# Attention heads with the next head's V projection spread through the current head's scores, and one score buffer in PSUM in place of two

## The chip, the cores and the metric

The kernel runs on one Trainium2 chip, on all 8 cores, each working on one sequence of the batch of 8. The metric is the device time of the slowest core in microseconds (us), lower is better. The engines of a core are named as in the profile: PE is TensorE's matmuls, PEld its weight loads, DVE is VectorE, ACT is ScalarE, POOL is GpSimd and SP is SyncE, which here only issues DMAs. Every core does the same program on its own sequence.

## What is computed

One layer in two halves on x of shape 8 x 2048 x 1024. The first half is a state-space block (projection, short convolution, a scan over 2048 steps with 16 states per channel, gate, projection), the second an attention block with mixtures of experts for V and for the output, then a feed-forward block. The changed part is the attention of the second half:

```python
def _moe_attn(x, Wq, Wk, Wv, Wo, Wsel_v, Wsel_o):       # H=16 heads, P=64, E=8 experts, D=1024
    q = _rope(jnp.einsum('bsd,hdp->bhsp', x, Wq))
    k = _rope(jnp.einsum('bsd,hdp->bhsp', x, Wk))
    gv = _gate(x, Wsel_v)
    v = jnp.einsum('bsd,bhse,hedp->bhsp', x, gv, Wv)
    att = jax.nn.softmax(jnp.einsum('bhsp,bhtp->bhst', q, k) / np.sqrt(P), axis=-1)
    o = jnp.einsum('bhst,bhtp->bhsp', att, v)
    go = _gate(x, Wsel_o)
    return jnp.einsum('bhsp,bhse,hepd->bsd', o, go, Wo)
```

For one head, V needs a product of all 2048 tokens with 8 experts x 64 columns (512 columns, contraction 1024), then a gated sum over the 8 experts.

## The kernel before

The program is one long sequence of stages, each with its own instruction block for every engine, tied by semaphores: `wge(engine, name, value)` makes an engine wait until a semaphore has the value, `inc` raises one when an instruction ends, and `dma(engine, name, out, in)` issues a DMA that raises one by 16 when it lands. Each engine takes its instructions strictly in the written order. The stage of interest is the heads stage, lines 1181 to 1391. Ahead of it all q and k are already computed and normed in SBUF (`xc_a`); behind it comes the output projection (its matmuls are line 1519), which starts when all heads are done.

For each of 16 heads `h`:

- **Loads.** POOL loads the head's V weights in two halves of 512 KB, `wvG[0]` and `wvG[1]`, in `wv_dma`. As both buffers together hold one head, `wv_dma(h+1)` waits until the last V matmul of head `h`. In POOL's queue `wv_dma(h+2)` stands behind the four `rlb` broadcasts of head `h`. SP waits for the last matmul of head `h-1` and then issues eight DMAs (`src_q`, `mhat`, `src_k`, on semaphore `hq`), which put the head's rows of q and k into `qT_aug` and `kT_aug`, one buffer each; behind them stand the four spills `o_spill(h-1)` of the head before.
- **V projection** (PE line 1300): 16 token tiles `st` of 8 matmuls of 128x512 each, into two PSUM buffers in `psF2`. DVE multiplies each tile by the gates (line 1372, `vgt`) and sums over the experts (line 1377, into `v_aug`).
- **Scores and softmax**, in four query chunks `qc` of 512: eight groups `grp` of two score matmuls (line 1314) into `psF1`, whose 2048 columns are two slots of 1024; ACT takes the exponential of a slot into `attT` (line 1339). A group waits for the exponential two groups back.
- **AV product** (line 1327): 16 matmuls after the eighth exponential of the chunk, with the row sums in row 64, into a half of `psF2`. Then ACT forms 1/sum in three small instructions on `lrow` (lines 1351 to 1355), and only then goes on to the exponentials of the next chunk; POOL broadcasts `lrow` into `rlb`; DVE multiplies (line 1388) into `ost2`, of which there are two, and SP spills `ost2` to `d_osp`.

PE's order is all 16 V tiles of the head, then the four chunks. The V tiles and the AV product share `psF2`, so the first V tile of the next head waits for the DVE product of the last chunk:

```python
for st in range(16):
    if h + st > 0:
        if st < 2:
            wge(t, "gv2", G2_V0 + GV_H * h)
```

and the spill of chunk `u` must have landed before chunk `u+2` may write its `ost2` (`wge(v, "os0" ..., OSP_TICK[u - 2])`).

## Time and profile before

| | us |
|---|---|
| median of 2 timed runs | 8076.92 (8053.67 to 8100.18) |
| profiled execution, its own time | 8038.43 |
| its span on the slowest core (core 7) | 8036.6 |
| spans of the 8 cores | 8011.4 to 8036.6 |

In the page of the profile a line of a group gives the source line, the engine, the operation, output<-inputs, the shapes and the count, then busy time in us and mean ns of one, then the idle time of the engine just before these instructions with what ended it. The chain of work that ended last is followed backwards from the end. PEclk, the granted clock of TensorE, is 1.00 at 2.4 GHz and 0.50 at 1.2 GHz.

### The profile page before, as it was taken

How to read it: one execution, taken by the hardware profiler on the slowest of the kernel's cores; microseconds unless marked ns; L12 is line 12 of the kernel's file. 1: busy time of each engine (PE TensorE's matmuls, PEld its weight loads, DVE VectorE, ACT ScalarE, POOL GpSimd, SP SyncE). 2: the span in 40 equal slices, each digit the busy share in tenths (PEclk: the TensorE clock that was granted, in tenths of full speed). 3: DMA queues.
4: the chain of work that ended last, by engine and by line, in shares of the span. 5: the costliest groups of instructions: out<-in, count | busy, mean ns of one | idle time of the engine just before them, and what ended most of it. 6: DMA issues, size and time to landing. Idle time of an engine off the chain costs nothing.

```text
span 8036.6 us, 45481 instructions; the slowest of 8 cores (8011.4 to 8036.6 us)
## 1 busy us (share of the span) xinstructions
PE 2897.7 (36%) x11136; PEld 1112.0 (14%) x11136; DVE 3912.7 (49%) x5725; ACT 1958.8 (24%) x2902; POOL 338.8 (4%) x639
## 2 busy tenths in 40 slices
PE   6200011000200011001613777777775636647272
PEld 3000000000000000000301222222222212223131
DVE  6189954998199945997131222222222343331414
ACT  4132312332132212222312333333331000021212
POOL 0100010000100010000100000000000000000000
PEclk9655556555655556555756777777776867778686
DMA  2600044000800053001395111111111111111211
GB/s 66 45 8 0 0 44 46 0 0 7 84 0 0 0 47 44 0 0 16 86 110 66 19 19 21 21 17 21 21 16 49 52 44 46 53 54 63 73 63 49
DMA packets 112654, 275.76 MB, mean 34 GB/s; under 512 B 19144, under 2 KB 39624, under 8 KB 111116
## 3 DMA queue, kind: packets, MB, share of 16 engines
q0 software_dynamic: 69200, 178.17, 16.9%
q1 hardware_dynamic: 33980, 77.91, 3.3%
q10 hardware_dynamic: 9216, 16.78, 0.6%
q8 instruction: 96, 1.57, 0.1%
q14 instruction: 162, 1.33, 0.1%
HBM read 339.04 MB, written 63.51 MB: 50 GB/s over the span
## 4 chain that ended last, share of the span: by engine, by line
DVE 34%; PE 29%; issue 11%; another core or an unknown queue 8%; ACT 7%; DMA 7%; SPq 1%; DVEq 1%; ACTq 0%; POOL 0%; POOLq 0%
DVE h_band L715 16%; PE psF L1300 6%; PE psF L1519 6%; PE psF L1327 5%; ACT attT L1339 4%; DVE h_band L727 4%; PE psF L1718 3%; PE psF L1730 3%; PE psF L1314 2%; DVE h_band L736 2%; DVE xc_a L1571 2%; DMA wzD<-winp_z 1%; PE psF L908 1%; PE psF L1500 1%
## 5 line engine op out<-in xcount | busy, mean ns | idle before, releaser
L715 DVE TENSOR_TENSOR_SCAN h_band<-daD,hcol,dxD 128x512 f16<-128x512 f32 x1024 | 1302.4, 1277 | 2.3
L626 ACT ACTIVATE daD<-dtD,c_A 128x512 f32<-128x512 f32 x1024 | 732.3, 721 | 1828.8 <-DVE h_band L715 1818.7
L593 PE MATMUL psA<-woD,xc_a 128*128 128x512 bf16 x256 | 70.7, 401 | 2762.0 <-DVE xc_a L765 2727.9
L1339 ACT ACTIVATE attT<-psF 128x1024 bf16<-128x1024 f32 x512 | 497.6, 1022 | 637.0 <-PE psF L1314 632.5
L1388 DVE TENSOR_TENSOR ost<-psF,rlbG 64x512 bf16<-64x512 f32 x64 | 42.4, 680 | 1136.1 <-DMA o_sp<-ost 522.5
L1300 PE MATMUL psF<-wvG,act_a 128*128 128x512 bf16 x2048 | 493.8, 396 | 175.5 <-DVE ost L1388 147.0
L1519 PE MATMUL psF<-xc_a 128*128 128x512 bf16 x2048 | 474.9, 397 | 30.7 <-DVE xc_a L1571 30.7
L1314 PE MATMUL psF<-qT_aug,kT_aug 65*128 65x512 bf16 x1024 | 385.1, 483 | 206.8 <-ACT attT L1339 204.1
L710 DVE TENSOR_TENSOR dxD<-uD,bb_sb 128x512 bf16<-128x512 bf16 x960 | 408.0, 425 | 95.6 <-DVE h_band L715 2.8
L1327 PE MATMUL psF<-attT,v_aug 128*65 128x512 bf16 x1024 | 383.2, 557 | 88.2 <-ACT attT L1339 88.2
L593 PEld LDWEIGHTS psA<-woD,xc_a 128*128 128x128 bf16 x256 | 22.4, 100 | 2806.6 <-issue 2790.7
L727 DVE TENSOR_TENSOR h_band<-h_band,cb_sb 128x512 f16<-128x512 f16 x1024 | 349.3, 419 | 6.7
L1718 PE MATMUL psF<-act_a,xc_a 128*128 128x512 bf16 x1024 | 244.4, 403 | 250.2 <-DMA xc_a<-w2b 250.1
L578 PE MATMUL psA<-act_a,wzD 128*128 128x512 bf16 x512 | 133.4, 410 | 555.0 <-DMA wzD<-winp_z 551.7
L1584 DVE TENSOR_TENSOR attn_acc<-attn_acc,psF 128x1024 f32<-128x1024 f32 x112 | 136.8, 1221 | 303.9 <-PE psF L1519 303.9
L1571 DVE TENSOR_TENSOR xc_a<-xc_a,psF 128x1024 bf16<-128x1024 bf16 x128 | 156.2, 1220 | 231.4 <-PE psF L1500 231.4
L1300 PEld LDWEIGHTS psF<-wvG,act_a 128*128 128x128 bf16 x2048 | 191.0, 100 | 478.1 <-issue 308.6
L1372 DVE TENSOR_TENSOR vgt<-psF,gv_tm 128x512 bf16<-128x512 f32 x256 | 177.1, 692 | 160.4 <-PE psF L1300 159.6
L1500 PE MATMUL psF<-xc_a,c_p 2*128 2x512 bf16 x256 | 115.8, 547 | 370.6 <-DVE xc_a L1571 240.7
L1875 DVE TENSOR_TENSOR attn_acc<-attn_acc,psF 128x1024 f32<-128x1024 f32 x48 | 58.6, 1221 | 391.0 <-PE psF L1730 391.0
L1519 PEld LDWEIGHTS psF<-xc_a 128*128 128x128 bf16 x2048 | 206.5, 101 | 305.7 <-issue 85.7
L697 DVE TENSOR_TENSOR uD<-dtD,xc_a 128x512 bf16<-128x512 f32 x64 | 44.3, 692 | 406.4 <-ACT dtD L620 400.2
(218 smaller groups left out, 3785.3 us busy)
## 6 DMA issues: line engine op xcount, KB each, us to landing
xc_a<-wob POOLq DMA_DIRECT2D x128, 256.0 KB, 4.6
wzD<-winp_z POOLq DMA_DIRECT2D x64, 256.0 KB, 3.8
woD<-woutT POOLq DMA_DIRECT2D x64, 256.0 KB, 4.8
wob<-wo POOLq DMA_DIRECT2D x1, 16384.0 KB, 305.7
wvG<-wv POOLq DMA_DIRECT2D x32, 512.0 KB, 6.0
xc_a<-w1b POOLq DMA_DIRECT2D x64, 256.0 KB, 6.3
xc_a<-w2b ACTq DMA_DIRECT2D x64, 256.0 KB, 7.8
xreD<-xin SPq DMA_DIRECT2D x16, 512.0 KB, 27.7
```

The lines of the kernel that those rows point to most:

```text
L626: inc(s.activation(daD[n % 2][:], dt[:], AF.Exp, scale=c_A[:, dc * NN + n: dc * NN + n + 1]), "da")
L710: fdx[n + 1] = inc(v.tensor_tensor(dxD[(n + 1) % 2][:], uD[:], bb_sb[:, (n + 1) * TW:(n + 2) * TW], op=OP.mult), "vf")
L715: last = v.tensor_tensor_scan(h_band[:, n * TW:(n + 1) * TW], daD[n % 2][:], dxD[n % 2][:], hcol[:, dc * NN + n: dc * NN + n + 1], op0=OP. ...
L727: fg[n] = inc(v.tensor_tensor(h_band[:, n * TW:(n + 1) * TW], h_band[:, n * TW:(n + 1) * TW], cb_sb[:, n * TW:(n + 1) * TW], op=OP.mult), ...
L1300: last = t.matmul(ps, srcT(k)[:, st * 128:(st + 1) * 128], wvG[(2 * h + k // 4) % 2][:, (k % 4) * 512:(k % 4 + 1) * 512], start=(k == 0), ...
L1314: last = t.matmul(psF1[:, slot + ti * 512: slot + (ti + 1) * 512], kT_aug[0:65, tt * 128:(tt + 1) * 128], qT_aug[0:65, qc * QCW:(qc + 1) * ...
L1327: last = t.matmul(po, v_aug[:, tt * 66: tt * 66 + 65], attT[:, tt * 512:(tt + 1) * 512], start=(tt == 0), stop=(tt == 15))
L1339: inc(s.activation(attT[:, (2 * grp) * 512:(2 * grp + 2) * 512], psF1[:, slot:slot + 1024], AF.Exp, scale=0.125), "gs")
L1519: last = t.matmul(ps[:, hf * 512:(hf + 1) * 512], o2sl(ui)[:, st8 * 128:(st8 + 1) * 128], wosl(u % 8)[:, hf * 512:(hf + 1) * 512], start=( ...
L1571: inc(v.tensor_tensor(o2sl(ui)[:, :], ostack[:, :], psF2[:], op=OP.mult), "ov")
L1718: last = t.matmul(ps, w1sl(m)[:, k * 128:(k + 1) * 128], ln0T(k)[:, cs:cs + 512], start=(k == 0), stop=(k == 7))
L1730: last = t.matmul(ps[:, hf * 512:(hf + 1) * 512], hidsl(m)[:, stl * 128:(stl + 1) * 128], w2sl(m)[:, hf * 512:(hf + 1) * 512], start=(m == ...
```

## The change

- PE, DVE and the semaphore counts follow one written list, `G_OPS`. It begins with the 16 V tiles of head 0. Then for each head `h` come its 36 units (four chunks of eight score groups and one AV product), and among them the 16 V tiles of head `h+1`: two ahead of the first score group, then one ahead of groups 2, 4 and 6 and ahead of the AV product of chunk 0; the same four places in chunks 1 and 2; and ahead of groups 2 and 4 in chunk 3. The last head has no V tiles in it.
- `v_aug` is doubled, one half for even heads and one for odd ones.
- The V tiles take the upper half of `psF1` (two buffers of 512 columns); the scores have the lower half, one slot of 1024 columns. A score group waits for the exponential one group back. `psF2` is left to the AV product, which waits for the DVE product two chunks back.
- `ost2` is four buffers with four semaphores, in place of two.
- The first V tile of a head waits for its weights (`fw0`, `fw1`); the first score group of a head waits for q and k (`hq`). The queues of POOL and SP keep their order of DMAs.

The core of the diff (removed lines are left out of the tensor and the vector block, whose old text is above):

```diff
-    v_aug = sbh("v_aug", [128, 16 * 66], BF16)
+    v_aug = sbh("v_aug", [128, 2 * 16 * 66], BF16)
     attT = sbh("attT", [128, 16 * 512], BF16)
     wvG = [sbh(f"wvG{i}", [128, 4 * 512], BF16) for i in range(2)]
-    ost2 = [sbh(f"ost2_{i}", [64, 512], BF16) for i in range(2)]
+    ost2 = [sbh(f"ost2_{i}", [64, 512], BF16) for i in range(4)]
...
+    G_OPS = []
+    for _st in range(16):
+        G_OPS.append(("v", 0, _st, 0))
+    for _h in range(16):
+        _vq = list(range(16)) if _h + 1 < 16 else []
+        _units = [(qc, grp) for qc in range(4) for grp in range(9)]
+        _issued = 0
+        for _j, (_qc, _grp) in enumerate(_units):
+            _tgt = min(16, ((_j + 1) * 16) // 36 + 2)
+            while _vq and _issued < _tgt:
+                G_OPS.append(("v", _h + 1, _vq.pop(0), 0))
+                _issued += 1
+            if _grp < 8:
+                G_OPS.append(("sc", _h, _qc, _grp))
+            else:
+                G_OPS.append(("av", _h, _qc, 0))
+        for _st in _vq:
+            G_OPS.append(("v", _h + 1, _st, 0))
...
-                    wge(gp, "gt", gtv((g - 2) // 2, 15))
+                    wge(gp, "gt", VT_TICK[(g - 2) // 2][15])
...
-                wge(sync, "gv2", G2_V0 + gvo(h, qc))
-                OSP_TICK[u] = dma(sync, "os0" if u % 2 == 0 else "os1",
+                wge(sync, "gv2", GVO[h][qc])
+                OSP_TICK[u] = dma(sync, f"os{u % 4}",
                                   d_osp[h, :, qc * QCW:(qc + 1) * QCW],
-                                  ost2[u % 2][:])
+                                  ost2[u % 4][:])
...
+        hq_done = [False] * 16
+
+        for op in G_OPS:
+            if op[0] == "v":
+                hh, st = op[1], op[2]
+                if st == 0:
+                    wge(t, "fw0", QG_WV2[hh][0])
+                    wge(t, "fw1", QG_WV2[hh][1])
+                if st >= 2:
+                    wge(t, "gv2", GVG[hh][st - 2])
+                elif hh >= 1:
+                    wge(t, "gv2", GVG[hh - 1][14 + st])
+                ps = psF1[:, 1024 + (st % 2) * 512: 1024 + (st % 2) * 512 + 512]
                 for k in range(8):
                     last = t.matmul(ps, srcT(k)[:, st * 128:(st + 1) * 128],
+                                    wvG[(2 * hh + k // 4) % 2][:, (k % 4) * 512:(k % 4 + 1) * 512],
                                     start=(k == 0), stop=(k == 7))
+                tick = inc(last, "gt")
+                assert tick == VT_TICK[hh][st]
+            elif op[0] == "sc":
+                h, qc, grp = op[1], op[2], op[3]
+                if not hq_done[h]:
+                    wge(t, "hq", HQ_TICK[h])
+                    hq_done[h] = True
+                gq = 8 * qc + grp
+                if h + gq > 0:
+                    wge(t, "gs", G2_S0 + GS_H * h + gq)
+                for ti in range(2):
+                    tt = grp * 2 + ti
+                    last = t.matmul(psF1[:, ti * 512:(ti + 1) * 512],
+                                    kT_aug[0:65, tt * 128:(tt + 1) * 128],
+                                    qT_aug[0:65, qc * QCW:(qc + 1) * QCW],
+                                    start=True, stop=True)
+                tick = inc(last, "gt")
+                assert tick == SCT_TICK[h][qc][grp]
+            else:
+                h, qc = op[1], op[2]
                 wge(t, "gs", G2_S0 + GS_H * h + 8 * (qc + 1))
+                wge(t, "gv2", GVG[h][15])
                 if qc >= 2:
+                    wge(t, "gv2", GVO[h][qc - 2])
+                elif h >= 1:
+                    wge(t, "gv2", GVO[h - 1][qc + 2])
                 po = bass.AP(psF2[:].tensor, psF2[:].offset + (qc % 2) * 512,
                              [[psF2[:].ap[0][0], 65], [1, QCW]])
+                vb = (h % 2) * 1056
                 for tt in range(16):
+                    last = t.matmul(po, v_aug[:, vb + tt * 66: vb + tt * 66 + 65],
                                     attT[:, tt * 512:(tt + 1) * 512],
                                     start=(tt == 0), stop=(tt == 15))
+                tick = inc(last, "gt")
+                assert tick == AVT_TICK[h][qc]
 
...
-                    wge(s, "gt", G2_T0 + gtsc(h, qc, grp))
-                    slot = (grp % 2) * 1024
+                    wge(s, "gt", SCT_TICK[h][qc][grp])
                     inc(s.activation(attT[:, (2 * grp) * 512:(2 * grp + 2) * 512],
-                                     psF1[:, slot:slot + 1024], AF.Exp,
+                                     psF1[:, 0:1024], AF.Exp,
                                      scale=0.125), "gs")
-                wge(s, "gt", G2_T0 + gtav(h, qc))
+                wge(s, "gt", AVT_TICK[h][qc])
...
+        for op in G_OPS:
+            if op[0] == "sc":
+                continue
+            if op[0] == "v":
+                hh, st = op[1], op[2]
+                wge(v, "gt", VT_TICK[hh][st])
+                if hh >= 2 and st == 0:
+                    wge(v, "gt", AVT_TICK[hh - 2][3])
+                if hh + st > 0:
                     wge(v, "gv2", vgr[0])
+                ps = psF1[:, 1024 + (st % 2) * 512: 1024 + (st % 2) * 512 + 512]
+                gvap = bass.AP(gv_tm[:].tensor, gv_tm[:].offset + st * 128 + hh * 8,
                                [gv_tm[:].ap[0], [0, 64], [1, 8]])
                 vg = vgt[:]
                 f1 = inc(v.tensor_tensor(vg.rearrange("p (a e) -> p a e", e=8),
                                          ps.rearrange("p (a e) -> p a e", e=8),
                                          gvap, op=OP.mult), "vf")
                 wge(v, "vf", f1)
+                vb = (hh % 2) * 1056
                 with nc.allow_low_precision(reason="8-term expert sum, fp32 internal"):
+                    tick = inc(v.tensor_reduce(
+                        v_aug[:, vb + st * 66: vb + st * 66 + 64],
+                        vg.rearrange("p (a e) -> p a e", e=8),
+                        axis=AX.X, op=OP.add), "gv2")
+                    vgr[0] = tick
+                assert tick == GVG[hh][st]
+            else:
+                h, qc = op[1], op[2]
                 u = h * NQC + qc
+                wge(v, "gt", AVT_TICK[h][qc])
                 wge(v, "oq0" if u % 2 == 0 else "oq1", OQ_TICK[h][qc])
+                if u >= 4:
+                    wge(v, f"os{u % 4}", OSP_TICK[u - 4])
                 po64 = bass.AP(psF2[:].tensor, psF2[:].offset + (qc % 2) * 512,
                                [[psF2[:].ap[0][0], 64], [1, QCW]])
+                tick = inc(v.tensor_tensor(ost2[u % 4][:], po64, rlb[u % 2][:],
+                                           op=OP.mult), "gv2")
+                assert tick == GVO[h][qc]
```

## Rows read from the trace of the kernel before

**Rows 1.** The page: the span, and the chain that ended last by engine.

```profile
span 8036.6 us, 45481 instructions; the slowest of 8 cores (8011.4 to 8036.6 us)
...
DVE 34%; PE 29%; issue 11%; another core or an unknown queue 8%; ACT 7%; DMA 7%; SPq 1%; DVEq 1%; ACTq 0%; POOL 0%; POOLq 0%
```

**Rows 2.** The chain in order of time, longest pieces (start us, us, what), heads stage.

```profile
4364.67 5.01 PE psF L1300 x16
...
5115.24 5.18 PE psF L1300 x16
5155.54 5.53 PE psF L1327 x16
...
5205.53 6.12 PE psF L1327 x16
...
5221.86 8.19 PE psF L1300 x24
...
6062.45 6.04 PE psF L1327 x16
```

**Rows 3.** Groups of instructions of the heads stage, 4358 to 6084 us, by line.

```profile
L1339 ACT ACTIVATE attT<-psF 128x1024 bf16<-128x1024 f32 x512 | 497.6, 1022 | 637.0 <-PE psF L1314 632.5 <-issue 0.4
L1300 PE MATMUL psF<-wvG,act_a 128*128 128x512 bf16 x2048 | 493.8, 396 | 175.5 <-DVE ost L1388 147.0 <-DMA kT_aug<-xc_a 18.3 <-DVE v_aug L1377 2.1
```

**Rows 4.** Timeline of head 7: its V stage, its last chunk's end, queues.

```profile
5105.83 1.77 SPq L212 DMA_DIRECT2D qT_aug<-xc_a  x3
...
5108.53 0.52 POOL L212 DMA_DIRECT2D rlbG<-lrow  x1 [16.45 <-ACT lrow L1355]
5110.27 5.37 SPq L212 DMA_DIRECT2D o_sp<-ost  x4
5113.81 1.28 DVE L1388 TENSOR_TENSOR ost<-psF,rlbG 64x512 bf16<-64x512 f32 x2 [34.47 <-DMA o_sp<-ost]
...
5115.24 31.01 PE L1300 MATMUL psF<-wvG,act_a 128*128 128x512 bf16 x128 [9.48 <-DVE ost L1388]
...
5146.81 1.11 POOL L212 DMA_DIRECT2D wvG<-wv  x2 [37.76 <-PE psF L1314]
```

**Rows 5.** The chain inside head 7: V tiles at full clock, score groups at half.

```profile
5120.49 3.61 PE psF L1300 x16
5124.10 0.08 issue
...
5150.91 1.03 ACT attT L1339
...
5152.07 1.02 PE psF L1314 x2
...
5153.18 1.02 ACT attT L1339
```

**Rows 6.** Timeline of the second chunk of head 7: end of AV, lrow, exponentials, scores.

```profile
5161.20 0.58 ACT L1351 CAST lrow<-psF 1x512 bf16<-1x512 f32 x1 [5.91 <-PE psF L1327]
...
5163.24 3.79 ACT L1339 ACTIVATE attT<-psF 128x1024 bf16<-128x1024 f32 x4
...
5165.33 0.59 PE L1314 MATMUL psF<-qT_aug,kT_aug 65*128 65x512 bf16 x2 [0.32 <-ACT attT L1339]
...
5167.80 0.68 DVE L1388 TENSOR_TENSOR ost<-psF,rlbG 64x512 bf16<-64x512 f32 x1 [19.89 <-DMA rlbG<-lrow]
...
5171.85 5.89 PE L1327 MATMUL psF<-attT,v_aug 128*65 128x512 bf16 x16 [1.38 <-ACT attT L1339]
```

**Rows 7.** Windows of head 7 (stretch, length, busy us of each engine with counts, PEclk, DMA share, GB/s).

```profile
5119.00:5146.00 27.00, 26.47 (x119) 10.48 (x118) 20.36 (x30) 0.00 (x0) 0.00 (x0) 1.00 0.00 1
5162.00:5166.00 4.00, 1.18 (x4) 0.26 (x4) 0.00 (x0) 3.88 (x5) 0.54 (x1) 1.00 0.40 16
5167.00:5171.70 4.70, 3.12 (x7) 0.41 (x6) 0.68 (x1) 3.92 (x5) 0.00 (x0) 0.50 0.00 0
```

**Rows 8.** The instructions on tile wvG: time from DMA issue to landing.

```profile
DMA to landing us min/median/max: 5.0/6.0/9.3
```

More of the change, by code:

```diff
@@ L1195, in _build @@
     QCW, NQC = 512, 4
-    GT_H = 16 + NQC * 9
     GS_H = NQC * 8
-    GV_H = 16 + NQC
-    gtv = lambda h, st: GT_H * h + st + 1
-    gtsc = lambda h, qc, grp: GT_H * h + 16 + 9 * qc + grp + 1
-    gtav = lambda h, qc: GT_H * h + 16 + 9 * qc + 9
-    gvg = lambda h, st: GV_H * h + st + 1
-    gvo = lambda h, qc: GV_H * h + 16 + qc + 1
-    gli = lambda h, qc: NQC * h + qc + 1
+    gli = lambda h, qc: NQC * h + qc + 1
+    G_OPS = []
[16 more added lines that the diff above has]
+            G_OPS.append(("v", _h + 1, _st, 0))
+    VT_TICK = [[0] * 16 for _ in range(16)]
+    SCT_TICK = [[[0] * 8 for _ in range(4)] for _ in range(16)]
+    AVT_TICK = [[0] * 4 for _ in range(16)]
+    GVG = [[0] * 16 for _ in range(16)]
+    GVO = [[0] * 4 for _ in range(16)]
+    _tk, _vk = cnt["gt"], cnt["gv2"]
+    for _op in G_OPS:
+        _tk += 1
+        if _op[0] == "v":
+            VT_TICK[_op[1]][_op[2]] = _tk
+        elif _op[0] == "sc":
+            SCT_TICK[_op[1]][_op[2]][_op[3]] = _tk
+        else:
+            AVT_TICK[_op[1]][_op[2]] = _tk
+    for _op in G_OPS:
+        if _op[0] == "v":
+            _vk += 1
+            GVG[_op[1]][_op[2]] = _vk
+        elif _op[0] == "av":
+            _vk += 1
+            GVO[_op[1]][_op[2]] = _vk
     QG_WV = [0] * 16
@@ L1280, in _ @@
         v.memset(kT_aug[64:65, :], 1.0)
-        inc(v.memset(v_aug[:].rearrange("p (t c) -> p t c", c=66)[:, :, 64:65], 1.0),
-            "v")
+        v.memset(v_aug[:, 0:1056].rearrange("p (t c) -> p t c", c=66)[:, :, 64:65],
+                 1.0)
+        inc(v.memset(v_aug[:, 1056:2112].rearrange("p (t c) -> p t c",
+                                                   c=66)[:, :, 64:65], 1.0), "v")
     G_ONES_V = cnt["v"]
@@ L1300, in _ @@
                     last = t.matmul(ps, srcT(k)[:, st * 128:(st + 1) * 128],
-                                    wvG[(2 * h + k // 4) % 2][:, (k % 4) * 512:(k % 4 + 1) * 512],
+                                    wvG[(2 * hh + k // 4) % 2][:, (k % 4) * 512:(k % 4 + 1) * 512],
                                     start=(k == 0), stop=(k == 7))
-                inc(last, "gt")
-            for qc in range(NQC):
-                for grp in range(8):
-                    gq = 8 * qc + grp
-                    if gq >= 2:
-                        wge(t, "gs", G2_S0 + GS_H * h + gq - 1)
-                    elif h >= 1:
-                        wge(t, "gs", G2_S0 + GS_H * h - 1 + gq)
-                    slot = (grp % 2) * 1024
-                    for ti in range(2):
-                        tt = grp * 2 + ti
-                        last = t.matmul(psF1[:, slot + ti * 512: slot + (ti + 1) * 512],
-                                        kT_aug[0:65, tt * 128:(tt + 1) * 128],
-                                        qT_aug[0:65, qc * QCW:(qc + 1) * QCW],
-                                        start=True, stop=True)
-                    inc(last, "gt")
+                tick = inc(last, "gt")
@@ L1326, in _ @@
                 for tt in range(16):
-                    last = t.matmul(po, v_aug[:, tt * 66: tt * 66 + 65],
+                    last = t.matmul(po, v_aug[:, vb + tt * 66: vb + tt * 66 + 65],
                                     attT[:, tt * 512:(tt + 1) * 512],
                                     start=(tt == 0), stop=(tt == 15))
-                inc(last, "gt")
+                tick = inc(last, "gt")
+                assert tick == AVT_TICK[h][qc]
     @block.scalar
@@ L1427, in _ @@
                 if gk == 0:
-                    wge(gp, "gt", GT_H * 16)
+                    wge(gp, "gt", AVT_TICK[15][3])
                 if gk >= 8:
@@ L1452, in _ @@
     def _(sync):
-        wge(sync, "gt", GT_H * 16)
+        wge(sync, "gt", AVT_TICK[15][3])
         wge(sync, "v", GVO_DONE)
@@ L1457, in _ @@
         wge(sync, "oq1", cnt["oq1"])
-        wge(sync, "os0", cnt["os0"])
-        wge(sync, "os1", cnt["os1"])
+        for osn in ("os0", "os1", "os2", "os3"):
+            wge(sync, osn, cnt[osn])
         dma(sync, "hq2", g1b[:], repl_ap(d_lng1, D))
```

39 lines of the change are left out of this document (4 added, 35 removed).

## The prediction

> **What bounds the kernel now.** I read the page first, for where the end of the kernel hangs: DVE has 34% of the chain and PE 29% [rows 1]. DVE's share lies in the scan of the first half, which the change doesn't touch. The chain in order of time then shows the heads stage. Its first V matmul starts at 4364.67 and its last AV product ends at 6062.45 + 6.04 = 6068.5, so the stage takes 1703.8 us, 106.5 us a head [rows 2]. A head has four parts, which follow one another on the path:
>
> - The V projection, 31.0 us on PE [rows 4].
> - Between two AV starts lie (5205.53 - 5155.54) / 3 = 16.7 us, so a chunk costs 16.7 us [rows 2]. In it ACT's eight exponentials stand end to end, PE mostly waits for them, then ACT waits for the AV product, then come `lrow`'s three small instructions.
> - The head's end. The last AV product ends at 5105.8, when SP's q and k loads start, and the first V matmul of the next head starts at 5115.24, 9.4 us later. DVE's product waited for a spill, which waited in SP's queue behind the loads [rows 4].
>
> Neither engine is full: ACT exponentials are 498 us of the 1704 and stood idle for 632 waiting for PE, above all through the V projections, where ACT has nothing to do [rows 3]. That idle time is what the interleaving can use: 31.0 us a head, and most of the 9.4. The budget of a head is thus 106.5 = 31 + 9.4 + 4 x 16.5.
>
> **Durations.** One V tile of eight matmuls at full clock: 16 matmuls with the pause behind them take 3.61 + 0.08, so 1.85 us a tile; twice the clock period gives 3.4 us at half [rows 5]. The 31 us stretch of V has a granted clock of 1.00 [rows 7]. AV, 16 matmuls, would be 3.7 us at full clock by the same row; it takes 5.9 now, as it starts at half clock [rows 6]. From the start of an exponential to the start of the matmuls that wait for it: 5152.07 - 5150.91 = 1.16 us. From the start of a score pair to that of its exponential at half clock: 5153.18 - 5152.07 = 1.11 [rows 5]; at full clock the pair takes 0.59 in place of 1.02 [rows 5, 6], so 0.68. The pair keeps PE for about 0.43 at full clock and 0.85 at half, by the matmul period of the V row.
>
> **The change part by part.**
>
> *One score slot.* Today ACT's next scores are ready when an exponential ends. With one slot each group pays the whole circle: 1.16 + 0.68 = 1.84 us at full clock and 2.27 at half, where an exponential back to back needs 3.79 / 4 = 0.95 [rows 6]. Where a V tile stands between, it lies beside the exponential but is longer: a pair of groups is exponential 1.16, scores 0.43, V tile 1.85, scores to exponential 0.68, together 4.12 us at full clock; at half 1.16 + 0.85 + 3.4 + 1.11 = 6.5.
>
> The Trainium skill (Perfetto Trace Analysis, section Matmuls) tells the kernel's author to rotate independent matmul groups through different PSUM banks, so that emptying one group overlaps with the next group's matmuls. It speaks against this part of the change. Without V tiles between them, the groups would lose 1.84 - 0.95 = 0.9 us each by the rows named above, 29 us over a head's 32; the V tiles take that place, so the trace can't say by itself how much of the rule's loss is left.
>
> *A chunk with four V tiles (chunks 0, 1, 2).* From its first exponential: three pairs, 12.4; then 1.16 + 0.43 + 1.85 = 3.4; then AV 3.7: 19.5 us at full clock. All at half clock: 19.5 + 5.4 and an AV that recovers as now, 6.0: 31 us. Ahead of the first exponential come `lrow`'s instructions, 5163.24 - 5161.1 = 2.15 us after AV, as now [rows 6].
>
> *Chunk 3 with two V tiles.* Two pairs 8.2, three circles of 1.84 = 5.5, last exponential 1.3, AV 3.7: 18.7 us at full clock.
>
> *The clock.* The rows show a full clock through dense V [rows 7], also through the 4 us behind an AV in which PE worked 1.18 us, and half clock in the score groups right behind that [rows 7]. So each chunk's fall comes from the PE pause while ACT does `lrow` and the first exponential. That pause stays: first score pair, then nothing for 2.15 + 1.16 less 0.43 = 2.9 us. Behind it the scores now alternate with V tiles, at full clock 2.7 us of PE work in 4.12. No row shows the clock in such a mixture; it lies between the dense V row, which keeps it, and the score row, which doesn't regain it at 3.12 us in 4.7. Bounds: nothing, or 31 - 19.5 = 11.5 us a chunk. I take a value nearer the dense row, as a V tile with the scores around it at half clock is 5.1 us without a pause, and cold V tiles do regain the clock in the V rows (16 matmuls in 5.2 where half clock throughout would be 6.8) [rows 2]: a loss of 2.0 us in chunks 1 and 2 each, none in chunk 0, which follows V tiles directly. In chunk 3 the groups behind the last V tile are as sparse as now: 2.0 again, 1.0 for slower scores and 2.2 to 2.4 for AV, 5.4 in all.
>
> *Head boundary.* The four `ost2` buffers remove the wait of DVE for the spill, and `psF2` no longer ties V to it. But PE's list has two V tiles of head h+2 right behind the last AV of head h, and they need `wv_dma(h+2)`. That stands in POOL's queue behind `rlb`, which waits for `lrow`: POOL issues `rlb` at 5108.53, 2.7 us after the AV, for 0.52; the two 512 KB loads are issued by +4.4 [rows 4], and land 6.0 us after issue in the median, 9.3 at most [rows 8]. They share the engines with SP's q and k loads, issued at the same time. The median alone gives 4.4 - 0.6 + 6.0 = 9.8 or a little over, the longest landing 13; I take V's start 11 us after the AV, where it is 9.4 now. Today the same load is issued at 5146.81, at the end of V, with a whole head to land [rows 4]. Then two cold V tiles: 5.2 us, or 6.5 where the chain has 24 slow matmuls in 8.19 [rows 2]; 5.6. Then scores 0.7. First exponential at +17.3.
>
> *DVE, ACT, SP.* DVE now takes two V instructions of 20.4 / 15 = 1.4 us a tile [rows 7] between its products. A product waits for `rlb` until 6.7 us after AV [rows 6] and holds the next V tile's sums by some 3 us; PE has a second V buffer and the next tile comes about 4 us later, so it costs nothing; with one buffer it would be 3 us a chunk. The spills, now four deep, landed a head ago. `hq` (q, k) lands before the weights. `v_aug` doubled costs one more memset of well under 1 us.
>
> **The sum.** A head: 17.3 + 19.5 = 36.8 for chunk 0; chunks 1 and 2 each 2.15 + 19.5 + 2.0 = 23.65; chunk 3 2.15 + 18.7 + 5.4 = 26.3: 110.4 us, against 106.5. The 31 us of V and the 9.4 of the boundary are gone as such, and come back as 17.3 at the boundary and 7 to 10 us more in each chunk.
>
> At the ends: V of head 0 no longer waits for q and k, whose load released it [rows 3], and starts some 3.5 us earlier, at 4361 (an estimate); 31.0 of V; then V of head 1 waits for its load, which can be issued only now, 1.1 + 6.0 = 7.1; V tiles and scores 6.3: first exponential at 4405.5. Head 0: + 19.5 + 47.3 + 26.3 = 4498.6. Fourteen heads of 110.4: 6044. Head 15 has no V: loads 7.8 and scores 0.7; each chunk seven circles of 2.27, 1.3, AV 6.0: 23.2; four of them and three times 2.15: 107.7. End 6152, against 6068.5: 84 us later. Behind it nothing changes. The profiled execution, 8038.4, would become 8122; it lies 38 us under the median of the timed runs, to which I add the same 84: 8077 + 84 = 8161 us.
>
> **Rivals.**
>
> *The clock holds (faster, or rather no slower).* If V tiles keep PE at full clock through every chunk, all 2.0s and the 5.4 go: 9.4 a head, 141 in 15 heads, and the end is 57 us earlier: 8020. With the boundary bound by q and k (7.8) in place of the weights, 3.2 x 15 = 48 less: 7972. The Trainium skill (Perfetto Trace Analysis, Optimization Strategy) says that interleaving regimes with different busiest engines may improve performance; this would be that case. For it: dense V never loses the clock. Against it: the pause behind each AV is still there. It decides, in sign, once the losses to the clock are under 9.4 - 5.6 = 3.8 us a head. More than 2% faster (7915) would need 105 us beyond 8020: some further 7 us a head, for which I see no source but both together and a little more.
>
> *The clock is lost in the mixture (slower).* All chunks at half clock add 11.5 in chunk 0, 9.5 in 1 and 2, 3 in chunk 3: 33.5 a head, 500 us: 8660. It passes 2% slower (8238) when 15% of that happens, 5 us a head; a slow chunk in three would do. For it: the score rows stay at half clock with PE at work two thirds of the time. Against: V tiles are dense.
>
> *All cores dense at once.* The Trainium skill (TensorE: Matmul & The Clock Gate, Part 1) states that a die with three or more cores in dense matmuls is held to 13/16 of the clock. By the dense row, a V tile would go from 1.85 to about 2.2, some 8 us a head and 8280 in all. All eight cores run this stage, and in the slowest one's dense V the granted clock is 1.00 [rows 7], so I give it little.
>
> **How the numbers follow.** The forecast, within 8080 to 8238: 0.51, and it is the likeliest case, 8161. The clock holds: 0.18. Lost in the mixture for over 5 us a head, or weights later than 13 us: 0.25. The 13/16 clock: 0.02. Faster by over 2%: 0.04. A measurement of this kernel tells about 2% from no change. So faster 0.04, within 2% 0.69, slower 0.27. The range takes in the held clock's 8020 and reaches into the lost clock, to a third of it: 8000 to 8340.
>
> **What would show it.** In the trace of after: V tiles of head h+2 start about 11 us after the last AV, released by the weights' DMA; ACT's exponentials are 1.84 to 2.3 us apart without a V tile and 4.1 a pair with one; chunks are 21 to 24 us apart; PEclk is 1.00 in most of chunks 0 to 2 and 0.5 in the last third of chunk 3; the wait of DVE for `o_sp` is gone. I am wrong if the boundary is under 8 us, if the chunks are over 26 us apart, or if the stage is under 1700 us.

## The result, and the profile after

| | before | after |
|---|---|---|
| median of the timed runs, us | 8057.8 (10 runs) | 8255.3 (11 runs) |
| ratio after/before, 95% interval | | 1.0236 (1.021 to 1.0263) |
| span of the profiled execution, slowest core | 8036.6 | 8271.0 |
| heads stage, first V matmul to last AV, mean of 8 cores | 1699.9 | 1867.9 |
| heads stage, fastest and slowest core | 1695 to 1704 | 1847 to 1909 |

The change makes the kernel 2.4% slower, 190 to 200 us. All ratios and core times leave out slow executions: those in which one die took over 1% longer than the other at a lower granted clock, and those over 1.5% above the fastest. Nearly all of the loss lies in the heads stage, which got 168 us longer in the mean over the cores and 205 us on its slowest core (core 0). On cores 4 to 7 the span grew by 166 us, and 161 of them are the stage. Cores 0 to 3 are longer outside the stage too, by about 25 us ahead of it on cores 0 and 1 and about 40 behind it on cores 2 and 3. There the granted clock is 0.81 for 330 us on the former and for 216 and 245 on the latter, a level that the trace of the kernel before doesn't have anywhere. The page after, its span, its chain, and then the groups of the stage (4350 to 6260 us on core 1, whose span is the longest), with busy time, mean ns of one, and idle time before with its releasers:

```profile
span 8271.0 us, 45544 instructions; the slowest of 8 cores (8178.9 to 8271.0 us)
...
DVE 33%; PE 31%; issue 10%; DMA 9%; another core or an unknown queue 8%; ACT 7%; DVEq 1%; ACTq 1%; SPq 0%; POOL 0%; POOLq 0%
```

```profile
L1337 PE MATMUL psF<-wvG,act_a 128*128 128x512 bf16 x2048 | 621.7, 461 | 238.1 <-DMA wvG<-wv 237.9
L1382 ACT ACTIVATE attT<-psF 128x1024 bf16<-128x1024 f32 x507 | 519.7, 1025 | 861.7 <-PE psF L1352 860.5
L1352 PE MATMUL psF<-qT_aug,kT_aug 65*128 65x512 bf16 x1014 | 373.0, 456 | 442.6 <-ACT attT L1382 433.9 <-DMA kT_aug<-xc_a 8.7
L1370 PE MATMUL psF<-attT,v_aug 128*65 128x512 bf16 x1008 | 268.0, 427 | 27.2 <-ACT attT L1382 27.1
```

and the score groups of the kernel before, in the same form:

```profile
L1314 PE MATMUL psF<-qT_aug,kT_aug 65*128 65x512 bf16 x1024 | 385.1, 483 | 206.8 <-ACT attT L1339 204.1
```

Beside this and [rows 3] the groups say what happened. The exponentials' idle time, which the change set out to use, has grown from 637 to 862 us. PE waited 434 us for exponentials before score groups, where it waited 204; that is the one slot. PE waited 238 us for `wvG`, a wait that was not among the releasers of [rows 3] at all. DVE's wait for the spill is gone: the V tiles no longer name `ost`. And a V matmul takes 461 ns in the mean where it took 396, so more of them now run at half clock. (Line 1337 after is line 1300 before, 1352 is 1314, 1370 is 1327, 1382 is 1339.)

The chain in order of time (start us, us, what), the longest pieces of one head, and the stage's first and last:

```profile
4389.77 18.39 PE psF L1337 x64
...
4877.45 11.87 DMA wvG<-wv
4889.56 5.19 PE psF L1337 x16
4910.84 3.47 PE psF L1370 x16
...
4941.22 3.47 PE psF L1370 x16
...
4966.44 3.47 PE psF L1370 x16
4990.62 5.88 PE psF L1370 x16
5000.34 10.26 DMA wvG<-wv
...
6272.48 4.96 PE psF L1370 x16
```

The reader sees three things. A DMA of 9 to 12.5 us stands in the chain at nearly every head boundary. AV products now take 3.5 us, as PE comes to them at full clock, except that of chunk 3, 5.9 as before [rows 6]. And the distances between them differ: 30.4 us for chunk 1 of this head, 25.2 for chunk 2, 24.2 for chunk 3. In another head the same chunk 1 took 21.2.

For all that follows I cut each head at its AV products, and took the mean over heads 1 to 14 and over the 8 cores. "Pause" is the time from the end of a head's last AV to the next V matmul; chunk 0 is counted from that AV's end to the end of its own, so it holds the pause, and in the kernels that keep V ahead of the scores the V projection too. The forecast row is the prediction's. The stage is the mean of the 8 cores of one profiled execution each. In four of them two cores have a granted clock of 0.81 for 150 to 245 us of the stage (cores 6 and 7 in "before, one slot", cores 4 and 5 in "before, four ost2" and in "two slots, weights early", cores 2 and 3 in "and DVE's order"); they took 13 to 35 us longer than the others, and the means contain it. Times in us.

| kernel | pause | chunk 0 | chunk 1 | chunk 2 | chunk 3 | head | stage | ratio to before |
|---|---|---|---|---|---|---|---|---|
| before | 9.9 | 56.0 | 16.8 | 16.9 | 17.0 | 106.7 | 1700 | |
| forecast for after | 11.0 | 36.8 | 23.6 | 23.6 | 26.3 | 110.4 | 1791 | 1.010 |
| after | 15.1 | 40.3 | 25.4 | 24.1 | 26.0 | 115.6 | 1868 | 1.0236 (1.0210 to 1.0263) |
| weights early | 0.0 | 31.6 | 23.0 | 24.3 | 26.1 | 105.0 | 1718 | 1.001 (0.997 to 1.005) |
| pause filled | 15.0 | 40.2 | 21.2 | 21.2 | 23.3 | 105.9 | 1723 | 1.017 (1.002 to 1.031) |
| both of these | 0.0 | 31.8 | 21.2 | 21.2 | 23.3 | 97.5 | 1606 | 0.988 (0.982 to 0.993) |
| two slots | 15.1 | 34.9 | 17.4 | 17.4 | 17.0 | 86.7 | 1401 | 0.964 (0.954 to 0.974) |
| two slots, weights early | 0.0 | 25.7 | 18.5 | 17.5 | 16.9 | 78.6 | 1288 | 0.948 (0.943 to 0.953) |
| and q, k double | 0.0 | 24.2 | 17.6 | 17.5 | 16.5 | 75.9 | 1241 | 0.942 (0.937 to 0.947) |
| and DVE's order | 0.0 | 17.8 | 15.7 | 15.8 | 16.9 | 66.2 | 1104 | 0.920 (0.912 to 0.927) |
| before, one slot | 9.9 | 64.8 | 24.2 | 24.2 | 24.0 | 137.2 | 2186 | 1.06 (one run) |
| before, four ost2 | 8.6 | 55.3 | 16.8 | 17.0 | 17.0 | 106.0 | 1689 | 0.999 (0.996 to 1.002) |

### The profile page after: what moved, and what is told of

It is laid out like the page before. It is cut to its first block, busy times and chain, and to the rows that moved or that the text cites. A ratio compares the mean times of both kernels' runs of the same rounds, so it can differ in the third digit from the quotient of the medians.

```text
span 8271.0 us, 45544 instructions; the slowest of 8 cores (8178.9 to 8271.0 us)
## 1 busy us (share of the span) xinstructions
PE 2892.7 (35%) x11136; PEld 1146.1 (14%) x11136; DVE 3911.3 (47%) x5726; ACT 1989.2 (24%) x2902; POOL 339.5 (4%) x639
## 4 chain that ended last, share of the span: by engine, by line
DVE 33%; PE 31%; issue 10%; DMA 9%; another core or an unknown queue 8%; ACT 7%; DVEq 1%; ACTq 1%; SPq 0%; POOL 0%; POOLq 0%
DVE h_band L715 15%; PE psF L1337 7%; PE psF L1571 6%; DVE h_band L727 4%; PE psF L1352 4%; ACT attT L1382 4%; PE psF L1370 3%; PE psF L1770 3%; PE psF L1782 3%; DMA wvG<-wv 2%; DVE h_band L736 2%; PE psF L908 2%; DVE xc_a L1623 2%; DMA wzD<-winp_z 1%
## 5 line engine op out<-in xcount | busy, mean ns | idle before, releaser
L1382 ACT ACTIVATE attT<-psF 128x1024 bf16<-128x1024 f32 x512 | 524.8, 1025 | 868.0 <-PE psF L1352 866.8
L1337 PE MATMUL psF<-wvG,act_a 128*128 128x512 bf16 x2048 | 621.7, 461 | 238.1 <-DMA wvG<-wv 237.9
L578 PE MATMUL psA<-act_a,wzD 128*128 128x512 bf16 x512 | 150.2, 452 | 542.8 <-DMA wzD<-winp_z 535.9
L1337 PEld LDWEIGHTS psF<-wvG,act_a 128*128 128x128 bf16 x2048 | 233.0, 115 | 593.9 <-issue 446.7
L1370 PE MATMUL psF<-attT,v_aug 128*65 128x512 bf16 x1024 | 273.0, 427 | 28.6 <-ACT attT L1382 28.6
```

Of the source, the lines that this page charges most:

```text
L1337: last = t.matmul(ps, srcT(k)[:, st * 128:(st + 1) * 128], wvG[(2 * hh + k // 4) % 2][:, (k % 4) * 512:(k % 4 + 1) * 512], start=(k == 0), ...
L1370: last = t.matmul(po, v_aug[:, vb + tt * 66: vb + tt * 66 + 65], attT[:, tt * 512:(tt + 1) * 512], start=(tt == 0), stop=(tt == 15))
L1382: inc(s.activation(attT[:, (2 * grp) * 512:(2 * grp + 2) * 512], psF1[:, 0:1024], AF.Exp, scale=0.125), "gs")
```

## The experiments

**Theory after the result.** Three losses outweigh the hidden V projection: the weights of head h+2 come late at the boundary; the single slot makes each group pay a round trip between PE and ACT; and PE, thinned by that, loses its clock in the chunks by a varying amount. The rivals were that the clock alone is the loss, whatever the slots; that the long chunks come from V tiles that wait for DVE; and that ACT bounds a chunk anyway, so that a slot costs nothing.

### Weights early

```diff
             for qc in range(NQC):
                 u = h * NQC + qc
+                if qc == 3 and h + 2 < 16:
+                    wv_dma(h + 2)
                 wge(gp, "gl", gli(h, qc))
...
-            if h + 2 < 16:
-                wv_dma(h + 2)
```

> The changed kernel with one edit: in POOL's queue the two weight loads of head h+2 stand ahead of the rlb broadcast of chunk 3, not behind it; they then wait for the last V tile alone, which ends about 10 us before the last AV. Theory (the boundary is bound by the weights' queue place): V tiles of head h+2 start right behind the AV, at full clock, and the first score group waits for q and k alone; the first exponential comes about 9 to 10 us after the last AV in place of 21, so 11 us a head and 150 to 165 us in all: about 8095. Rival (the clock is the loss, the boundary only where it shows): the pause moves to q and k and the clock losses in the chunks grow; under 60 us.

Measured: ratio 1.001, the stage 150 us shorter than after. The pause is gone. First the boundary in the changed kernel, the chain in order of time:

```profile
4651.09 0.51 POOL rlbG L212
4651.60 0.56 POOL wvG L212
4652.16 11.10 DMA wvG<-wv
4663.50 1.87 PE psF L1337 x4
```

Then the timeline of PE in the experiment, at a boundary, with the idle time and its releaser in brackets:

```profile
5030.52 5.87 PE L1370 MATMUL psF<-attT,v_aug 128*65 128x512 bf16 x16 [1.48 <-ACT attT L1382]
5036.23 3.62 PE L1337 MATMUL psF<-wvG,act_a 128*128 128x512 bf16 x16
5044.60 1.01 PE L1352 MATMUL psF<-qT_aug,kT_aug 65*128 65x512 bf16 x2 [4.75 <-DMA kT_aug<-xc_a]
```

The two V tiles stand right behind the AV, at full clock, 3.6 us in place of 4.9 to 6.6. Then PE waits for k, 8.2 us after the AV. The time from issue of a weight load to its landing, as the instructions on tile `wvG` show it, changed as well, first after, then the experiment:

```profile
DMA to landing us min/median/max: 5.0/9.5/12.5
```

```profile
DMA to landing us min/median/max: 5.0/6.5/9.4
```

With the edit the two halves of a head's load fly without the q and k loads, in the last groups of chunk 3; in the changed kernel they fly together with the q and k loads, with the spills behind them, and one takes 9.5 us in the median in place of the 6.0 of [rows 8]. PE waits for both halves, so the second one counts. In the medians over the 8 cores it landed 7.1 us after its issue before, 11.1 after, and 7.1 again in the experiment. The theory's 150 to 165 us and its 8095 are met (150 us of stage, 8075.5 for the profiled execution). The rival said under 60 us and larger clock losses; chunks 1 to 3 together went from 75.5 to 73.4, not up. So the boundary cost 10.6 us a head, 8.7 in chunk 0 and most of the rest in chunk 1, which got through at full clock 70 times of 112 in place of 23. It is as much as separates the changed kernel from the kernel before.

### Pause filled

```diff
                 tick = inc(last, "gt")
                 assert tick == SCT_TICK[h][qc][grp]
+                if grp == 0 and qc >= 1:
+                    if qc >= 2:
+                        wge(t, "gv2", GVO[h][qc - 2])
+                    elif h >= 1:
+                        wge(t, "gv2", GVO[h - 1][qc + 2])
+                    for _f in range(12):
+                        t.matmul(psF2[:, (qc % 2) * 512:(qc % 2) * 512 + 512],
+                                 srcT(0)[:, 0:128], srcT(0)[:, 0:512],
+                                 start=True, stop=True)
```

> The changed kernel with 12 matmuls of 128x512 more behind the first score group of chunks 1, 2 and 3, into the idle half of psF2, whose result nothing reads: they fill PE's pause while ACT does lrow and the first exponential. They add work and take no wait away. Theory (the pause behind an AV drops the clock, and chunks then run at half clock for one or several tiles): chunks 1 and 2 take 21.2 to 21.5 us every time in place of 21.2 to 30.7, chunk 3 about 23.5 in place of 26, the spread between cores shrinks; 100 to 130 us less, about 8140. Rival (the long chunks come from V tiles that wait for DVE behind the rlb broadcast): no change, or up to 30 us slower.

Measured: in heads 1 to 14 chunks 1 and 2 took 21.2 us on every core, none over 21.5; chunk 3 fell from 26.0 to 23.3; the spread of the stage between the cores shrank from 63 us to 10 (from 30 us, if only cores 4 to 7 of the changed kernel are taken, where the trace has no clock of 0.81). The stage is 145 us shorter, with more work in it. The timed comparison is too wide to say more than that (1.002 to 1.031); the reading rests on the chunks. A slow chunk of the changed kernel, the timeline of PE on core 1:

```profile
4914.12 0.60 PE L1352 MATMUL psF<-qT_aug,kT_aug 65*128 65x512 bf16 x2
4917.65 1.01 PE L1352 MATMUL psF<-qT_aug,kT_aug 65*128 65x512 bf16 x2 [2.93 <-ACT attT L1382]
4918.46 3.62 PE L1337 MATMUL psF<-wvG,act_a 128*128 128x512 bf16 x8
4921.87 1.06 PE L1352 MATMUL psF<-qT_aug,kT_aug 65*128 65x512 bf16 x2
4924.20 1.01 PE L1352 MATMUL psF<-qT_aug,kT_aug 65*128 65x512 bf16 x2 [1.27 <-ACT attT L1382]
4925.00 3.62 PE L1337 MATMUL psF<-wvG,act_a 128*128 128x512 bf16 x8
```

and a window of it (stretch, length, busy us of PE, PEld, DVE, ACT and POOL, granted clock, DMA share, GB/s):

```profile
4919.00:4932.00 13.00, 10.47 (x26) 3.21 (x25) 3.44 (x5) 4.01 (x5) 0.00 (x0) 0.50 0.00 0
```

The pause behind the AV is 2.93 us. Behind it every V tile takes 3.4 us and a pair of groups 4924.20 - 4917.65 = 6.55, as the prediction's half-clock sum had it; and in 13 us with PE at work 81% of the time the clock stays at 0.50. The same place with the pause filled, timeline of PE on core 0, and a window:

```profile
4959.35 0.60 PE L1352 MATMUL psF<-qT_aug,kT_aug 65*128 65x512 bf16 x2
4959.78 2.75 PE L1364 MATMUL psF<-act_a 128*128 128x512 bf16 x12
4962.87 0.59 PE L1352 MATMUL psF<-qT_aug,kT_aug 65*128 65x512 bf16 x2 [0.33 <-ACT attT L1391]
4963.30 1.89 PE L1337 MATMUL psF<-wvG,act_a 128*128 128x512 bf16 x7
```

```profile
4963.00:4977.00 14.00, 10.15 (x45) 4.11 (x45) 4.72 (x7) 7.17 (x7) 0.00 (x0) 1.00 0.13 5
```

The very same mixture, with PE busy 10.15 us of 14, keeps the full clock. The half clock doesn't always last, though. In the next chunk of the changed kernel on core 1 the full clock came back in the second V tile, and the granted clock of that window is a mean of both levels:

```profile
4950.00:4966.00 16.00, 12.20 (x41) 4.41 (x40) 4.82 (x7) 6.32 (x7) 0.00 (x0) 0.76 0.00 1
```

Of the 224 chunks 1 and 2 of heads 1 to 14 in the changed kernel, 52 took 21.2 to 21.6 us, 24 over 30, and 148 lay between, most of them near 22.9, 23.9, 25.2 and 27.8: the clock came back after one or several tiles. With the pause filled all 224 are in the first group. So the pause is what lets the clock fall; how long it then stays down differs from chunk to chunk, and why was not tested. The rival of DVE's wait falls for this kernel: the matmuls change nothing for DVE, and the long chunks went.

### Both of these

> The changed kernel, one score slot, with the early weights and the 12 unread matmuls behind the first score group of chunks 1 to 3: both named losses other than the slot are taken away. Theory: chunk 0 31 us, chunks 1 and 2 21.2, chunk 3 23.3: 97 us a head in place of 115.6, about 7950; what is left above the kernel with two slots is the slot's price. Rival (the early weights take the clock loss away by themselves, so the two gains overlap): no better than the early weights alone, 8075 in its profile.

Measured: 97.5 us a head, ratio 0.988. The two edits alone took 10.6 and 9.7 us a head from 115.6, together 18.1, so they add up but for 2 us, about what the early weights alone give back in chunk 1: the losses of boundary and clock are two, not one. What is left, still with one slot, is slightly under the kernel before. So interleaving does pay for the slot once the other two losses are out, and just that.

### Before with one slot

```diff
-                    slot = (grp % 2) * 1024
+                    slot = 0
```

at PE and at ACT, and PE's wait for the exponential one group back.

> The kernel before with one edit: one score slot of 1024 columns in place of two, V still ahead of the scores. It prices the lost slot alone. Theory: seven circles of 2.27 us at half clock and an AV of 6: chunks take 24 to 25 us in place of 16.9, 30 us a head, 480 us in all, about 8540. Rival (ACT's exponentials bound the chunk anyway, PE's 1.0 us fits beside): under 100 us more.

Measured: 8575.7 in a single execution beside a median of 8075; the stage 486 us longer, 478 on the six cores without a clock of 0.81. The chain in order of time shows the circle, one round in 2.27 us:

```profile
5019.08 1.03 ACT attT L1337
5020.25 1.02 PE psF L1312 x2
5021.35 1.03 ACT attT L1337
```

Chunks take 24.2 us, the 24 to 25 of the theory; the rival's 100 us are out. The lost slot costs 30.5 us a head where nothing stands between the groups.

### Two slots

The changed kernel with its order of work, but the V tiles go to `psE`, whose two PSUM banks hold nothing in this stage, and the scores have two slots in `psF1` again (ACT and DVE read from there; those lines are left out):

```diff
-                ps = psF1[:, 1024 + (st % 2) * 512: 1024 + (st % 2) * 512 + 512]
+                ps = psE[:, (st % 2) * 1024:(st % 2) * 1024 + 1024].bitcast(F32)
...
-                    wge(t, "gs", G2_S0 + GS_H * h + gq)
+                    wge(t, "gs", G2_S0 + GS_H * h + gq - 1)
+                slot = (grp % 2) * 1024
```

> The changed kernel with one edit: the V tiles go to the two PSUM banks of psE, idle in this stage, and the scores have their two slots in psF1 again; the order of the work is that of the changed kernel. Theory (the one slot makes each group pay the circle score, exponential, score, and thins PE so that its clock falls): a pair of groups with a V tile between is bound by PE at about 2.8 us in place of 4.1 to 6.5, chunks 0 to 2 take 17 to 18 us in place of 24 to 27, chunk 3 about 17, granted clock near 1.0 with V tiles; 25 to 30 us a head, about 7850. Rival (V tiles among the scores cost the clock whatever the slots): chunks stay above 21 us and the whole above 8100.

Measured: ratio 0.964, the stage 467 us shorter than after; 28.9 us a head. The timeline of PE in a chunk of it:

```profile
5011.65 1.03 PE L1353 MATMUL psF<-qT_aug,kT_aug 65*128 65x512 bf16 x4
5012.51 1.89 PE L1337 MATMUL psE<-wvG,act_a 128*128 128x512 bf16 x8
5014.24 1.03 PE L1353 MATMUL psF<-qT_aug,kT_aug 65*128 65x512 bf16 x4
```

A pair of groups with its V tile costs 2.6 us, PE has no gap, and the chunks are 17.4 us at full clock with the V projection in them, where [rows 2] have 16.7 without it. The rival (the clock is lost whatever the slots) is out. The pause of 15.1 us stays as it was: the slots have nothing to do with the boundary. The 28.9 us hold two things. With the pause filled and one slot a head takes 105.9 us, with two slots 86.7, both with chunks 1 and 2 at full clock; with the weights early as well it is 97.5 and 78.6. So the circle of the one slot costs 19 us a head by itself, and the other 10 are the clock that it loses. The order of work of the changed kernel was therefore not the main trouble; where its V tiles took their PSUM from was.

### Two slots and weights early, then q and k in two buffers

> Both edits on the changed kernel: the V tiles in psE with two score slots, and the weight loads ahead of the last rlb broadcast. Theory (two independent losses): the 27 us a head of the slots and the 9 to 10 us of the boundary add up; a head takes about 77 us in place of 115, the boundary wait on the weights is gone, and the score groups of a head start when q and k land, 8.2 us after the last AV; about 120 us under the two slots alone, 7600 in the profile. Rival (with the chunks shorter the weight load comes late again, as V tile 15 and the last AV are nearer): half of that gain, with PE waiting on the weights for several us a head.

Measured: 78.6 us a head, ratio 0.948. The pause is gone and 8.1 us a head with it; PE now waits for k alone at the boundary. For the next step `qT_aug` and `kT_aug` are two buffers each, loaded a head ahead on their own semaphores:

```diff
-            if h >= 1:
-                wge(sync, "gt", AVT_TICK[h - 1][3])
+            qT_aug, kT_aug = qT_augs[h % 2], kT_augs[h % 2]
+            if h >= 2:
+                wge(sync, "gt", AVT_TICK[h - 2][3])
```

> The kernel of two slots and early weights, and q and k of the head in two buffers each, loaded a head ahead on two semaphores. Theory: nothing is left at the boundary, every chunk costs 17 to 18 us and a head 69 to 71, another 8 us a head, about 7480 in the profile. Rival: POOL's rlb broadcast, which now stands behind a weight load that waits for V tile 15, or DVE behind it, becomes the wait at the boundary; then a head stays over 74.

Measured: 75.9 us a head and 0.942, not the 69 to 71 of the theory. Its rival named the wait: DVE behind the broadcast. One of the waits of the stage in this kernel (who for whom, us in total, times, longest), and the timeline of DVE and PE behind an AV:

```profile
PE psE L1343 <- DVE v_aug L1431: 111.7, 44, 5.0
```

```profile
4816.52 0.68 DVE L1446 TENSOR_TENSOR ost<-psF,rlbG 64x512 bf16<-64x512 f32 x1 [9.01 <-DMA rlbG<-lrow]
4817.13 0.67 DVE L1425 TENSOR_TENSOR vgt<-psE,gv_tm 128x512 bf16<-128x512 f32 x1
...
4818.74 1.89 PE L1343 MATMUL psE<-wvG,act_a 128*128 128x512 bf16 x8 [1.57 <-DVE v_aug L1431]
```

DVE stands 9.0 us before its product until the broadcast of `lrow` lands, with a finished V tile behind it in its list; PE has filled both V buffers and waits.

### DVE's order

In DVE's list the product of a chunk is put behind the next two V tiles; the rest is as before.

```diff
+        if _op[0] == "v":
+            D_OPS.append(_op)
+            _held = [[a, n - 1] for a, n in _held]
+            while _held and _held[0][1] <= 0:
+                D_OPS.append(_held.pop(0)[0])
...
+                _held.append([_op, 2])
```

> The kernel of two slots, early weights and double q and k, with one more edit: in DVE's list the product of each chunk stands behind the next two V tiles in place of ahead of them, so that DVE does them while the rlb broadcast is on its way. Theory (with the chunks this short, DVE's wait for rlb holds back V tiles, and PE waits 5 us a head for them): PE's wait on v_aug goes, chunk 0 falls from 24 to about 19, a head from 75.8 to about 71, another 70 us: about 7515 in the profile. Rival (it is PE and ACT that bound it, the wait only shows there): under 20 us.

Measured: 66.2 us a head, ratio 0.920: 9.7 us a head, where 5 were expected. The wait of PE that was seen in the kernel with q and k double, 112 us in 15 heads, is 7 of them; what the rest was is not shown. Waits of DVE on core 4:

```profile
DVE vgt L1437 <- PE psE L1357: 548.2, 203, 11.0
...
DVE ost L1458 <- DMA rlbG<-lrow: 73.1, 17, 16.3
```

DVE's wait for the broadcast fell from 640 us (core 7 of the kernel with q and k double) to 73, chunk 0 from 24.2 to 17.8 us, and chunks 1 and 2 from 17.5 to 15.7. This is the fastest version tried, 8% under the kernel before; it has the changed kernel's order of PE's work, kept to the letter.

### Before with four ost2

The `ost2` buffers and their semaphores alone, on the kernel before.

> The kernel before with the four ost2 buffers and their semaphores alone, V ahead of the scores and two score slots as before. Theory: the first V tile of a head waits no more for the spill but for q and k, which land 8.2 us after the last AV where the wait is 9.8 now: 1.6 us a head, 25 us in all, 0.3%. Rival (the spill's wait was covered by q and k all along): no change at all in the boundary.

Measured: the pause fell from 9.9 to 8.6 us, the stage by 11 us, the ratio is 0.999 (0.996 to 1.002). The stage is 14 us shorter on the six cores without a clock of 0.81. The spill's wait is gone as a releaser, but PE then waited for DVE's product still, which waits for the broadcast: the theory's 1.6 us a head came as 1.3, and its releaser, q and k, did not. This part of the change works, and is worth almost nothing.

## Why the prediction was right or wrong

The direction and the mechanism were right, the size was not: 84 us were forecast and 190 to 200 came. The forecast case (8080 to 8238) was missed by 17 us; what came is the case beside it, the one with weights later than 13 us, at its lower end. The prediction gave 0.27 to a kernel over 2% slower and 0.69 to one within 2%, so the direction is its forecast's, but the size is one that it held less likely.

- **One slot.** The pair with a V tile between was put at 4.12 us at full and 6.5 at half clock. Measured 4.02 (from 4853.05 to 4857.07 on core 1, in the first half of a chunk 3) and 6.55. Right, and the 24 us chunk of the bare slot too, in the kernel before with one slot. The bank rule of the Trainium skill (Perfetto Trace Analysis, Matmuls) is borne out: two slots, with the same order of work, take 467 us off the stage. The prediction left open how much of the rule's loss the V tiles cover. It put that loss at 29 us a head without V tiles between; with them the circle alone still cost 19 with the clock held, and the clock that it loses 10 more.
- **The clock in the mixture.** A full-clock chunk is 21.2 us against 21.65 forecast; the loss was taken as 2.0 in each of chunks 1 and 2, it was 4.2 and 2.9. This step failed in its size. The prediction held that cold V tiles regain the clock, as they do in a run of sixteen matmuls without a gap. In the mixture they often did so late, or not at all: 24 chunks of 224 ran at half clock to their end, with PE busy 81% of the time. The rows then had bounds of 0 and 11.5 us for this and I leaned to the dense end too far. One reading is off as well: "a slow chunk in three" was said to carry the kernel past 2%; at 9.5 us each, one in six gives the 5 us a head. And the sign of being wrong that was set for chunks, over 26 us apart, did show in single chunks (up to 30.4), though not in the mean.
- **Cores.** This loss falls differently on each core and head, and the metric is the slowest of eight cores. In the profiled execution the stage lies within 9 us on the 8 cores before and within 63 after. In the metric it weighs little: over the executions with core times on record (28 before, 12 after) the slowest core lies 37 us above the mean of the cores before and 44 after, while the mean grew by 169 us, from 8042 to 8211.
- **Chunk 3.** 26.3 forecast, 26.0 measured; its AV started cold as forecast.
- **Head boundary.** The queue place was read rightly and the wait was named with its releaser; its size, 11 us, was 15.1. The 6.0 us of [rows 8] are a median over both halves of loads that flew without q and k, in the scores of the kernel before. Two things were wrong with it. PE waits for the second half, whose median was 7.1: with it the sum is 4.4 - 0.6 + 7.1 = 10.9, which the one us that was added happened to cover. And beside q and k the second half takes 11.1: issued 3.9 us after the AV, it lands at 15.0. The prediction said that they share the engines, and added one us for it; the range it gave, to 13, lay under the mean. 4.1 us a head, 57 us: the largest single error.
- **Both errors in the sum.** Boundary +4.1, chunk 0 without the pause -0.6, chunks 1 and 2 +2.2, chunk 3 -0.3: 5.4 us a head, 75 us; head 0, whose V tiles wait for a load of their own, 5 more. The forecast stage of 1791 and these give 1871, where 1868 was measured in the mean.
- **DVE, SP, ACT.** The wait for the spill went, as forecast, and on cores 0, 1, 4 and 6 of the changed kernel no V tile of the stage waits for DVE, so DVE's wait for the broadcast cost nothing there. It became the bound only when everything else was out of the way.
- **The rival of interleaving** (the Trainium skill, Perfetto Trace Analysis, Optimization Strategy: interleaving regimes with different busiest engines may improve performance): not in the changed kernel. With two slots it came true, 1700 to 1401 us, the pause of 15.1 us a head still in it. The prediction put the held clock at 8020, 57 us faster than before. Held by filler matmuls, the head is 105.9 and the sum for a held clock (110.4 - 9.4 = 101.0, plus 4.1 for the boundary) has 105.1; the stage is still 23 us longer than before, as the late weights take back what the clock gives.
- **The rival of the 13/16 clock** (the Trainium skill, TensorE: Matmul & The Clock Gate, Part 1) was given little, and rightly for the sum, but it did show in the profiled execution. V tiles in the changed kernel took 1.73 us between starts or 3.41, the two levels, in nearly all of the stage; but cores 0 to 3 each spent 41 to 45 us of it at a granted clock of 0.81, where V matmuls start 0.263 us apart, and not 0.216. By the clocks' ratio that is at most 45 x 3/16 = 8 us a core (an estimate), of a stage that grew by 168; head 0 is 10 us longer on cores 0 and 1 than on the others. In the trace it stood on two cores of a die at a time, and not on the whole die, as the rule has it. The granted clock of 1.00 in dense V [rows 7] was that of one execution. A window on core 0, in the V projection of head 0:

```profile
4385.60:4406.60 21.00, 20.92 (x81) 8.51 (x80) 13.82 (x21) 0.00 (x0) 0.00 (x0) 0.81 0.00 1
```

## What to carry to other kernels

Interleaving two stages needs room in every resource that they share: before a double buffer is given up for it, look for banks that idle in this stage; here they lay beside the ones that were split, and the difference was 467 us of a stage of 1868. When work is moved a stage earlier, follow what it reads back through the queue that loads it, and price that load beside the DMAs that will fly with it, not by its median where it flew alone. And behind an interleaving look again at every in-order list: an engine that waits for a slow broadcast holds up finished work behind it, and moving one instruction back by two places gave 9.7 us a head.

## What the runs showed of the hardware

- In one mixture of matmuls both clock levels can last: 1.00 over 14 us with PE busy 10.15 us, 0.50 over 13 us with PE busy 10.47. The half clock came behind a pause of 2.9 us ahead of the chunk, and does not always cost the same: of 224 chunks behind such a pause 52 took 21.2 to 21.6 us, 24 over 30, and the rest regained the clock on the way. Twelve matmuls whose result is not read, 2.6 us, made it 21.2 to 21.5 every time. What in the pause decides for a single chunk was not tested.
- Once the clock is left to such pauses the cores of one execution drift apart in the stage: within 9 us before, 63 us after (30 us on the four cores without a clock of 0.81), 10 us with the pause filled.
- A third level of the granted clock, 0.81, shows for tens of us at a time on two cores of a die together, while the die's other two show 1.00 or 0.50. In the changed kernel it is on cores 0 and 1 in stretches between 4386 and 4466 us and on cores 2 and 3 in stretches between 4707 and 5639 us (each core's own time); in the fastest version it is on cores 2 and 3 for 150 us of the stage, which take 18 us longer than the rest. V matmuls then start 0.263 us apart in place of 0.216. What starts it was not tested.
- Two 512 KB loads of POOL, issued 0.56 us apart, landed 5.1 and 7.1 us after their issue in the median when the q and k loads did not fly with them, and 8.8 and 11.1 beside eight loads of 0.5 MB in all and the spills on SP's queue. Which of these takes most of it was not tried.
